# Split second products in the first expert layer of a twelve-layer decoder

## What was changed

The second products take the same split form. GpSimd cuts the second weights into `second_high` and `second_low`, two buffers each; ScalarE rounds the gated hidden tile into `h_high` and VectorE subtracts it into `h_low`, as the other expert layers do. To make room, the hidden tile, the transposed gates and the normalized input move into a free part of the next layer's weight area, and the mask's bytes move to the end of the same area. VectorE's order for an expert is now: gate the hidden tile, subtract the weights of two experts ahead, subtract the hidden tile, mix.

```diff
-        self.hide8 = self.keep("hide8", [P, B, M], U8)
...
+        self.hide8 = self.areas[1][:, self.areas[1].shape[-1] - B * M // 4:].bitcast(U8).rearrange("p (b m) -> p b m", b=B)
...
-    split_second = kind != "relu"
+    own_second = kind == "relu"
...
+        second_high, second_low = ([sb(f"{n}{j}", P, HC, D, dt=F32R) for j in range(2 if own_second else 0)]
+                                   for n in ("second_high", "second_low"))
+
+        if own_second:
+            h0, h1, small = (tile[:, 0, :, :] for tile in core.spare("L1_xattn", (1, HC, N), (1, HC, N), (1, 1, N)))
+            h, gate_t = (h0, h1), small[0:E, 0, :]
...
             def second(i):
-                pe.wait_ge(h_low_ready if split_second else weighed_ready, i + 1)
-                pe.wait_ge(early_low, min(i + 1, EARLY))
-                after(pe, w_ready, i + 1 - EARLY)
+                pe.wait_ge(h_low_ready, i + 1)
+                if own_second:
+                    pe.wait_ge(second_split, i + 1)
+                else:
+                    pe.wait_ge(early_low, min(i + 1, EARLY))
+                    after(pe, w_ready, i + 1 - EARLY)
...
-                    if split_second:
-                        ins = split_products(pe, y_bank(m), [parts(i, w2_name, k, m) for k in range(HC)],
...
+                    if own_second:
+                        weights = [tuple(tile[i % 2][:, k, m * P:(m + 1) * P] for tile in (second_high, second_low)) for k in range(HC)]
                     else:
-                        (w,) = core.weights(layer, f"{w2_name}_{order[i]}")
-                        for k in range(HC):
-                            ins = pe.matmul(y_bank(m), w[:, k, m * P:(m + 1) * P], h[i % 2][:, k, :], start=(begins and k == 0),
-                                            stop=(ends and k == HC - 1))
+                        weights = [parts(i, w2_name, k, m) for k in range(HC)]
+                    ins = split_products(pe, y_bank(m), weights, [(h_high[i % 2][:, k, :], h_low[i % 2][:, k, :]) for k in range(HC)],
+                                         first=begins, last=ends)
...
-                if split_second:
-                    act.wait_ge(weighed_ready, i + 1)
-
-                    after(act, y_made, i - 1)
-                    nc.scalar.copy(h_high[i % 2][:, :, :], h[i % 2][:, :, :]).then_inc(h_high_ready, 1)
+                act.wait_ge(weighed_ready, i + 1)
+
+                after(act, y_made, i - 1)
+                nc.scalar.copy(h_high[i % 2][:, :, :], h[i % 2][:, :, :]).then_inc(h_high_ready, 1)
...
+        if own_second:
+            @block.gpsimd
+            def _(pool):
+                for i in range(count):
+                    w, high, low = core.weights(layer, f"{w2_name}_{order[i]}")[0], second_high[i % 2], second_low[i % 2]
+                    core.weights_here(pool, layer, pieces[order[i] // 2 * 2])
+                    if i == 0:
+                        need(pool, given, *range(KC))
+                    else:
+                        pool.wait_ge(found, 1)
+
+                    after(pool, y_made, i - 1)
+                    nc.gpsimd.tensor_copy(high[:, :, :], w).then_inc(second_cut, 1)
+                    pool.wait_ge(second_cut, i + 1)
+                    nc.gpsimd.tensor_tensor(low[:, :, :], w, high[:, :, :].bitcast(F32), ALU.subtract).then_inc(second_split, 1)
...
             for i in range(count):
                 if gated[i]:
                     hidden(i)
+                    if own_second:
+                        rest_of_weights(i + ahead + 1)
+                        low_hidden(i)
+                        if beside:
+                            beside[1](dve, i)
+                        continue
...
-    xn = sb("xn", P, KC, N)
+    *_, xn = core.spare("L1_xattn", (1, 4, N), (1, 4, N), (1, 1, N), (1, KC, N))
+    xn = xn[:, 0, :, :]
```

More of the change, by code:

```diff
@@ L1670, in experts @@
         x_high, x_low = (sb(n, P, KC, N, dt=F32R) if firsts else None for n in ("x_high", "x_low"))
-        h = two("h", P, HC, N)
-        h_high, h_low = ([sb(f"{n}{j}", P, HC, N, dt=F32R) for j in range(2 if split_second else 0)] for n in ("h_high", "h_low"))
+        second_high, second_low = ([sb(f"{n}{j}", P, HC, D, dt=F32R) for j in range(2 if own_second else 0)]
[4 more added lines that the diff above has]
+        else:
+            h, gate_t = two("h", P, HC, N), sb("gate_t", E, N)
+        h_high, h_low = ([sb(f"{n}{j}", P, HC, N, dt=F32R) for j in range(2)] for n in ("h_high", "h_low"))
         act_g = two("act_g", P, N) if kind == "glu" else None
@@ L1677, in experts @@
         gate_high, gate_low, unit = sb("gate_high", E, N, dt=F32R), sb("gate_low", E, N, dt=F32R), sb("unit", E, E, dt=F32R)
-        gate_t = sb("gate_t", E, N)
         (block, logits_ready, step, exped, found, turned, taken, gate_split, gate_made, h_made, h_ready, unit_ready, weighed_ready,
-         h_high_ready, h_low_ready, w_high_ready, w_ready, x_high_ready, x_ready, y_made, y_taken) = mem.enter_context(
+         h_high_ready, h_low_ready, w_high_ready, w_ready, x_high_ready, x_ready, y_made, y_taken, second_cut,
+         second_split) = mem.enter_context(
             phase(core, "logits_ready", "step", "exped", "found", "turned", "taken", "gate_split", "gate_made", "h_made", "h_ready",
                   "unit_ready", "weighed_ready", "h_high_ready", "h_low_ready", "w_high_ready", "w_ready", "x_high_ready", "x_ready", "y_made",
-                  "y_taken"))
+                  "y_taken", "second_cut", "second_split"))
         def h_bank(i, m):
@@ L1753, in second @@
                 for m in range(KC):
-                    if split_second:
-                        ins = split_products(pe, y_bank(m), [parts(i, w2_name, k, m) for k in range(HC)],
-                                             [(h_high[i % 2][:, k, :], h_low[i % 2][:, k, :]) for k in range(HC)],
-                                             first=begins, last=ends)
-                    else:
-                        (w,) = core.weights(layer, f"{w2_name}_{order[i]}")
-                        for k in range(HC):
-                            ins = pe.matmul(y_bank(m), w[:, k, m * P:(m + 1) * P], h[i % 2][:, k, :], start=(begins and k == 0),
-                                            stop=(ends and k == HC - 1))
+                    if own_second:
+                        weights = [tuple(tile[i % 2][:, k, m * P:(m + 1) * P] for tile in (second_high, second_low)) for k in range(HC)]
+                    else:
+                        weights = [parts(i, w2_name, k, m) for k in range(HC)]
+                    ins = split_products(pe, y_bank(m), weights, [(h_high[i % 2][:, k, :], h_low[i % 2][:, k, :]) for k in range(HC)],
+                                         first=begins, last=ends)
                 ins.then_inc(y_made, 1)
@@ L1848, in hidden @@
             def hidden(i):
-                if split_second:
-                    after(dve, h_low_ready, i - 1)
+                after(dve, h_low_ready, i - 1)
                 if kind == "glu":
@@ L1868, in low_hidden @@
             def low_hidden(i):
[L1870 to L1874, removed]
+                dve.wait_ge(h_high_ready, i + 1)
+                after(dve, y_made, i - 1)
+                low_part(nc, h_low[i % 2][:, :, :], h[i % 2][:, :, :], h_high[i % 2][:, :, :]).then_inc(h_low_ready, 1)
             def rest_of_weights(i):
```

## What the kernel has to compute

```python
def _L0_ffn_ref(x, gate_w, gate_b, w1, b1, w2, b2):
    E, H, K = (8, 512, 2)
    logits = xf @ gate_w + gate_b
    probs = jax.nn.softmax(logits, axis=-1)
    gates, expert_idx = jax.lax.top_k(probs, K)
    h = jax.nn.relu(jnp.einsum('nc,ech->neh', xf, w1) + b1)
    expert_out = jnp.einsum('neh,ehc->nec', h, w2) + b2
    onehot = jax.nn.one_hot(expert_idx, E, dtype=xf.dtype)
    weights = jnp.einsum('nk,nke->ne', gates, onehot)
    out = jnp.einsum('ne,nec->nc', weights, expert_out)
```

## Where the time went without the edit

| | |
|---|---|
| time, median of 2 runs | 589.42 us (588.89 to 589.95) |
| the profiled execution's own time | 594.68 us |
| its span on the core shown (core 1) | 592.9 us |
| granted clock, die 0 / die 1 | 0.940 / 0.946 |
| busy: PE, DVE, ACT, POOL | 522.8, 301.3, 238.8, 66.2 us |
| experts of this layer in the trace | first products from 171.26, last second product ends about 232.1 us |

### Its profile

The page is one execution under the profiler, slowest core; times in us unless marked ns, Lnnn a source line. Parts: engine busy times, 40 slices in busy tenths (PEclk is TensorE's granted clock), DMA queues, the critical chain, the costliest instruction groups (busy, mean ns, idle before and its releaser), DMA issues.

```text
span 592.9 us, 11670 instructions; the slowest of 8 cores (582.9 to 592.9 us)
## 1 busy us (share of the span) xinstructions
PE 522.8 (88%) x4713; PEld 424.4 (72%) x4713; DVE 301.3 (51%) x801; ACT 238.8 (40%) x546; POOL 66.2 (11%) x90
## 2 busy tenths in 40 slices
PE   6988899994879999999986787899989999998997
PEld 4667677873658997788865565775768668577996
DVE  2645572148456552556533648843450522726675
ACT  1546473335053552466432224623133115144452
POOL 2263000010010002700040220000000031020000
PEclk9899799996799999899996797699999999998899
DMA  8914300040391001000064100001014729300000
GB/s 242 307 67 85 134 3 2 0 153 2 104 346 68 0 1 36 2 3 2 3 219 155 74 1 1 2 3 51 2 31 192 257 93 323 129 1 0 2 1 19
DMA packets 9733, 46.16 MB, mean 78 GB/s; under 512 B 3408, under 2 KB 6096, under 8 KB 7248
## 3 DMA queue, kind: packets, MB, share of 16 engines
q1 hardware_dynamic: 8528, 45.28, 22.5%
q10 hardware_dynamic: 1152, 0.13, 0.1%
HBM read 44.88 MB, written 0.26 MB: 76 GB/s over the span
## 4 chain that ended last, share of the span: by engine, by line
PE 69%; DVE 18%; ACT 6%; issue 4%; DMA 1%; DVEq 1%; PEldq 1%; POOL 0%; PEld 0%; SPq 0%; POOLq 0%; ACTq 0%
PE banks L299 18%; PE banks L135 7%; PE banks L1761 5%; PE banks L365 3%; PE banks L347 3%; PE banks L1280 3%; PE banks L1270 3%; PE banks L2004 2%; PE banks L2516 2%; PE banks L2522 2%; PE banks L469 2%; PE banks L1741 2%; PE banks L1296 2%; PE banks L356 1%; PE banks L2046 1%
## 5 line engine op out<-in xcount | busy, mean ns | idle before, releaser
L135 PE MATMUL banks<-sb_zero 128*128 128x256 f32 x346 | 89.9, 396 | 8.3 <-DVE sb_weights L956 4.1
L135 PEld LDWEIGHTS banks<-sb_zero 128*128 128x128 f32 x346 | 66.4, 197 | 19.6 <-issue 10.1
L1651 ACT CAST w_high<-sb_weights 128x768 fp32r<-128x768 f32 (+2 forms) x34 | 28.0, 829 | 47.7 <-DVEq L195 26.6
L383 ACT ACTIVATE sq<-cen 128x256 f32<-128x256 f32 x34 | 12.7, 418 | 75.1 <-DVE cen L415 75.0
L299 PE MATMUL banks<-x_high,w_high 128*128 128x256 f32 x136 | 41.4, 305 | 1.3 <-DVE x_low L290 1.2
L299 PE MATMUL banks<-x_low,w_high 128*128 128x256 f32 x136 | 39.8, 293 | 0.0
L299 PE MATMUL banks<-x_high,w_low 128*128 128x256 f32 x136 | 39.8, 293 | 0.0
L1334 ACT ACTIVATE sb_weights<-sb_weights,neg 128x257 f32<-128x257 f32 x64 | 27.7, 502 | 18.3 <-DVE neg L1398 18.3
L1655 DVE TENSOR_TENSOR w_low<-sb_weights,w_high 128x768 fp32r<-128x768 f32 (+2 forms) x29 | 27.9, 963 | 12.2 <-ACT w_high L1651 12.2
L299 PE MATMUL banks<-h_high,w_high 128*128 128x256 f32 x68 | 24.4, 359 | 8.4 <-DVE h_low L290 8.0
L1761 PE MATMUL banks<-h,sb_weights 128*128 128x256 f32 x128 | 29.5, 385 | 0.3 <-DVE h L1863 0.3
(11 more groups left out here) (370 smaller groups left out, 1186.2 us busy)
## 6 DMA issues: line engine op xcount, KB each, us to landing
sb_weights<-in_L_ffn_weights SPq DMA_DIRECT2D x5, 2048.0 KB, 12.9
sb_weights<-in_L_ffn_weights SPq DMA_DIRECT2D x3, 2304.0 KB, 19.0
sb_weights<-in_L_attn_weights SPq DMA_DIRECT2D x1, 2561.0 KB, 15.8
sb_weights<-in_L_xattn_weights SPq DMA_DIRECT2D x1, 2433.0 KB, 11.2
sb_weights<-in_L_xattn_weights SPq DMA_DIRECT2D x1, 2313.0 KB, 16.6
sb_weights<-in_L_xattn_weights SPq DMA_DIRECT2D x1, 2176.0 KB, 11.2
sb_ctx_t<-in_ctx_t SPq DMA_DIRECT2D x1, 2056.0 KB, 23.4
sb_weights<-in_L_attn_weights SPq DMA_DIRECT2D x1, 2056.0 KB, 9.8
```

Of the source, the lines that this page charges most:

```text
L135: pe.matmul(bank, self.zero[:, :].broadcast_to([P, P]), self.zero[:, :].broadcast_to([P, bank.shape[-1]]), start=True, stop=True)
L1651: nc.scalar.copy(w_high[i % PARTS][:, :], whole(order[i])).then_inc(done, 1)
```

## Forecast, written ahead of the run

TensorE was taken to set the pace, waiting on the new ScalarE and VectorE chain. Shorter periods, the start and the lower clock summed as -0.8 + 2.0 + 0.8 = +2.0 us, giving 591.4 us, range 588.2 to 594.6.

## Measured

The kernel now needs 4.2% more time.

| | before | after |
|---|---|---|
| time, median | 592.69 us (10 runs) | 616.4 us (11 runs) |
| ratio, 95% interval | | 1.0416 (1.0385 to 1.0446) |
| profiled execution, span | 592.9 us | 616.7 us |
| this layer's expert stage, mean of the 8 cores (61.0 to 64.2, 83.4 to 86.3) | 62.3 us | 84.6 us |
| from the end of that stage to the end of the span, mean of the cores | 358.2 us | 358.7 us |

The stage is read on each core's timeline, from the start of VectorE's subtraction `x_low` to the end of its last addition into `x`. It grew by 22.3 us, which is nearly all of the 23.7 us between the medians. Some executions of either kernel take longer with the cores of one die at a lower clock (617.9 us for the kernel before, beside 592.93), and the ratios leave them out.

What follows compares the result with a forecast made beforehand.

Steps and rivals of the forecast that it cites:

- GpSimd has more than a period for its two operations and should not be waited for.: Loop over experts: GpSimd's cast and subtraction of the second weights fit within one period, adding nothing to the sum.
- contention of GpSimd with VectorE: Mentioned as pushing against the 588.0 us case, where parts are always ready; no size or chance of its own.
- The chain of ScalarE and VectorE: Loop: cast, two subtractions and handovers take about 3.85 us against TensorE's 3.5 us; period about 6.8 us.
- TensorE's wait: Loop, before each expert's second products: TensorE waits some 0.3 us for the gated tile's parts.
- The start: First second product: two VectorE subtractions come between, +2.4 us, less 0.4 for the shorter product, +2.0 us.
- The 0.8 us put on the clock there: Start of the stage: after the idle time, part of a product runs at the 1.2 GHz level, 0.8 us added.
- the end of the stage: Last expert: the longer chain eats what the split saves, so it breaks even.
- The rival theory: From the experiments, not the prediction: cast, subtractions and rounding too long by themselves; time above 611 us; no chance given.

## Review

### Why the forecast was wrong

**Main cause.** The forecast was 591.4 us, 2.0 us more than the 589.42 then known of the kernel before; the kernel took 616.4 us beside 592.69, a ratio of 1.0416. GpSimd's cuts of the second weights and VectorE's operations with two inputs in SBUF exclude each other, and VectorE's wait lies on the chain to TensorE's second products. The subtraction of the gated tile took 3.38 us in the loop instead of 1.23, ending 1.08 us behind GpSimd's. With GpSimd's cuts left out but for one expert's, made where they met nothing, and all else of the change kept, the stage fell from 84.6 to 64.6 us (62.3 before the change) and the time to 597.21 us beside 592.74.

**Where the 22.3 us of the stage went**, by differences between kernels (mean of the cores):

- 16.7 us: the cuts of the last six experts in the loop (84.6 with them, 67.9 without).
- 3.3 us: the first two experts' cuts, made beside the routing and just behind it (67.9 with both, 64.6 with one made behind the routing). Beside them the subtraction of the normalized input took 1.00 us instead of 0.69, and a routing operation 1.96 us instead of 0.17, so that the routing's transposes came 7.4 us behind the first product instead of 5.6. The rest of the 3.3 us isn't traced to an operation.
- 2.3 us: the rest of the change (64.6 against 62.3).

Across these shares, 8.3 us came back with TensorE's clock: with its waits before the second products filled with products of zeros, TensorE kept 1.00 in the loop and the stage took 76.3 us, though the subtraction of the gated tile still lasted 3.38 us. Part of this belongs to the first expert's wait of 2.62 us, which the change has without GpSimd too.

The whole times follow the stage only roughly. With the last six experts' cuts left out the kernel took 604.35 us at a stage of 67.9; with all cuts made, but behind the subtraction of the gated tile and off the routing, 603.78 us at a stage of 71.9. From the end of the stage on, these two took 360.7 and 359.2 us (mean of the cores), the kernel after the change 358.7; what moves that stretch isn't known.

**The step that failed: "GpSimd has more than a period for its two operations and should not be waited for."** It held as far as it went: its cast and subtraction take 1.04 and 2.37 us of a 6.95 us period, and TensorE never waited for `second_low` last. But GpSimd was judged as an engine by itself. What counts is the sum of what can't run side by side: 3.4 us of GpSimd, two subtractions of 1.23 us and 1.67 us of mixing are 7.5 us, more than the period of 6.95. The forecast named contention of GpSimd with VectorE as something that would push the other way and put it into the sum at nothing; it cost 20.0 us of the stage (84.6 against 64.6), with the lower clock behind the waits.

**The chain of ScalarE and VectorE, forecast at 6.8 us a period, was right where GpSimd kept out of it.** With six or seven experts' cuts left out the period was 6.67 us, TensorE's wait 0.23 us (forecast 0.3).

**The start, forecast at +2.4 us for the first second product, was about right by itself** (mean of the cores 13.9 us behind the first product against 11.7, without GpSimd beside the routing). The 0.8 us put on the clock there was too low, with and without GpSimd. With one expert's cuts alone TensorE waited 2.62 us before its first second products, and on the slowest core the next 25 products ran 0.21 us apart instead of 0.12: about 2.3 us by these two paces. The first period took 8.8 us (mean of the cores) where the kernel before had 6.94. So it is partly luck that the rest of the change cost 2.3 us beside a forecast of 2.0: a dearer clock was offset by the shorter periods behind it, 6.67 us where 6.8 was forecast, and, by difference, by the end of the stage.

**The rival theory, a chain that is too long whatever GpSimd does, fell.** It asked for over 611 us with GpSimd out of the loop; that kernel took 604.35 us at a period shorter than before the change.

**Moving the work doesn't cure it.** With the cuts begun only behind the subtraction of the gated tile and off the routing, that subtraction was back at 1.23 us, but VectorE's mixing went from 1.67 to 4.60 us an expert, VectorE was busy 7.00 of 7.00 us, the period was 8.0 us, and the time 603.78 us. I had expected 592 to 596 us of that kernel, having counted the subtractions alone among the large operations that GpSimd blocks.

**Left open.** With one expert's cuts alone the kernel is 4.5 us slower between medians while its stage is 2.3 us longer; what happens in the other 2 us no run settles. That the exclusion comes from ports that the two engines share is the account of the Trainium skill's page "SBUF — State Buffer" (section "Who interferes with whom"); the runs show only which operations exclude each other, and for how long.

### What to carry to other kernels

Before giving GpSimd work beside VectorE, add its time to that of all of VectorE's operations with two SBUF inputs in the same period. Here the sum, 7.5 us, was above the period of 6.95, and the work cost at both places in the loop where it was tried; that a sum below the period would be free is not shown, and as the wait is for a whole instruction, look at which operation on the critical chain would stand behind it. A wait on TensorE can be paid a second time at the lower clock: products of zeros in the waits gave back 8.3 of the 22.3 us.

### What the runs showed of the hardware

- A blocked operation shows as busy, not as idle: 3.38 us of `h_low` on VectorE and 3.28 us of `second_low` on GpSimd, alone 1.23 and 2.37 us. The length against that of a like operation is what gives it away.
- Which operations are blocked depended on their inputs: two in SBUF (subtractions, the mixing, even 128x16) stood still; one in SBUF and one in PSUM (a 128x1024 multiplication, 1.22 us beside GpSimd's cast and subtraction, as alone) or only one (a reduction, 0.17 us) did not.
- GpSimd's cast blocks as its subtraction does: of four mixing operations that take 0.48 us each, one stood behind the cast for 1.26 us and one behind the subtraction for 2.63 us, the four together 4.60 us where alone they take 1.67.
- TensorE's two levels, 2.4 and 1.2 GHz, show in the spacing of equal products, 0.12 and 0.21 us. Over the eight cores 34 of the loop's 40 waits of 2.03 to 2.41 us were followed by 12 to 16 products at the lower one, and six were not. With GpSimd behind the subtraction of the gated tile and off the routing, some waits of 1.55 us were followed by it as well.
